# Re-placing node features by TensorE transposes, one ScalarE copy for the extension, and earlier loads of x

## The diff under test

Three things change. The features are put back into the PSUM bank by four transposes of TensorE from `h_nat`, and no longer by a ScalarE copy from `h_ext`. The extension (columns 128 to 191 of `h_ext`) is written for every quad by a ScalarE copy out of PSUM, right behind the copy of the 128 columns; before, that was so for the first quad alone, and GpSimd wrote it from `h_ext` for the 15 others. The semaphore `extended` goes. And the second, third and fourth group of x loads are issued at chunks 262, 268 and 272 instead of 268, 272 and 278.

```diff
-EXTEND_AT = 8
...
-        LOAD_X = {257: range(0, 3), 268: range(3, 8), 272: range(8, 12), 278: range(12, NQ)}
+        LOAD_X = {257: range(0, 3), 262: range(3, 8), 268: range(8, 12), 272: range(12, NQ)}
...
# GpSimd
                 pool.wait_ge(h_ext_ready, n // QCH + 1)
-                if n >= QCH:
-                    pool.wait_ge(extended, n // QCH)
...
-            def extend(u):
-                pool.wait_ge(h_ext_ready, u + 1)
-                nc.gpsimd.tensor_scalar(h_ext[:, QUAD * u:QUAD * u + QUAD, N:EXT], h_ext[:, QUAD * u:QUAD * u + QUAD, 0:EXT - N],
-                                        1.0, None, ALU.mult).then_inc(extended, 1)
...
# ScalarE
                 whole = node_bank(u).rearrange("p (b n) -> p b n", n=N)
-                if u == 0:
-                    nc.scalar.copy(h_ext[:, 0:QUAD, N:EXT], whole[:, :, 0:EXT - N])
-                nc.scalar.copy(h_ext[:, QUAD * u:QUAD * u + QUAD, 0:N], whole).then_inc(h_ext_ready, 1)
+                nc.scalar.copy(h_ext[:, QUAD * u:QUAD * u + QUAD, 0:N], whole)
+                nc.scalar.copy(h_ext[:, QUAD * u:QUAD * u + QUAD, N:EXT], whole[:, :, 0:EXT - N]).then_inc(h_ext_ready, 1)
...
-            def place(u):
-                act.wait_ge(y_rested, u + 1)
-                nc.scalar.copy(node_bank(u).rearrange("p (b n) -> p b n", n=N), h_ext[:, QUAD * u:QUAD * u + QUAD, 0:N])\
-                  .then_inc(placed, 1)
...
# TensorE
+            def place(u):
+                pe.wait_ge(y_rested, u + 1)
+                transposes(u).then_inc(placed, 1)
...
-                for at, do in ((TURN_AT, turn), (NODE_AT, node_products)):
+                for at, do in ((TURN_AT, turn), (NODE_AT, node_products), (PLACE_AT, place)):
...
# VectorE
                     dve.wait_ge(placed, u)
-                    dve.wait_ge(extended, u)
```

More of the change, by code:

```diff
@@ L194, in two_layers @@
             "y_mm", "y_high", "y_rested", "y_mid", "y_split"))
-        placed, pool_diff, copies_counted, stat_squares, extended = (sem(n) for n in (
-            "placed", "pool_diff", "copies_counted", "stat_squares", "extended"))
+        placed, pool_diff, copies_counted, stat_squares = (sem(n) for n in (
+            "placed", "pool_diff", "copies_counted", "stat_squares"))
         diff_ready, abs_ready, prod_ready, taken, counted, kept_ready, shift_mm, shift_ready = (sem(n) for n in (
@@ L515, in _ @@
             for n in range(CHUNKS):
[L516 to L519, removed]
+                u = step_at(n, LOW_AT)
+                if u is not None:
+                    low(u)
                 if n in POWER_AT:
@@ L676, in _ @@
                         sums(part)
-                for at, do in ((NORM_AT, normalise), (EXT_AT, turn_out), (HIGH_AT, high), (MID_AT, middle), (PLACE_AT, place)):
+                for at, do in ((NORM_AT, normalise), (EXT_AT, turn_out), (HIGH_AT, high), (MID_AT, middle)):
                     u = step_at(n, at)
@@ L689, in nodes_out @@
                     act.wait_ge(placed, NQ - 1)
-                    act.wait_ge(extended, NQ - 1)
                 act.wait_ge(weighted, u + 1)
```

## What the kernel has to compute

```python
# x: 64 graphs x 128 nodes x 128 channels; adj: 64 x 128 x 128
h = relu(layernorm(x))
D = abs(h[:, :, None, :] - h[:, None, :, :])          # all pairs of nodes of a graph
t = einsum('bijc,oc->bijo', D, W1) + b1               # 64 outputs
t = leaky((t - mean(t)) / sqrt(var(t) + EPS) * g1 + be1)
A = softmax(where(adj > 0, t @ W2.T + b2, NEG))
y = batchnorm_leaky(einsum('bij,bjc->bic', A, h) @ Wg.T + bg)
x = x + concat([h, y]) @ Wt.T + bt
x = x + graph_attention(relu(layernorm(x)), adj)      # second layer: W, a
```

## Where the time went without the edit

| | before |
|---|---|
| median of 3 runs | 1098.06 us (1096.56 to 1099.72) |
| profiled execution's own time | 1099.72 us |
| its span | 1097.7 us |
| TensorE busy | 1031.8 us (94%) |
| VectorE busy | 1028.4 us (94%) |
| ScalarE busy | 999.3 us (91%) |
| GpSimd busy | 620.0 us (56%) |
| chain that ended last | ACT 34%, DVE 25%, PE 25%, issue 13% |

### One profiled run, no edit

How to read it: one execution, slowest core, us unless ns; L and a number is a source line. 1 busy time by engine, 2 the same in 40 slices (tenths; PEclk the granted TensorE clock), 3 DMA queues, 4 the chain that set the end, 5 groups by cost and what they waited for, 6 DMA issues and landing times.

```text
span 1097.7 us, 17300 instructions
## 1 busy us (share of the span) xinstructions
PE 1031.8 (94%) x6202; PEld 447.4 (41%) x6218; DVE 1028.4 (94%) x1334; ACT 999.3 (91%) x1252; POOL 620.0 (56%) x358
## 2 busy tenths in 40 slices
PE   5998998999999899999999989999999999898997
PEld 2333433433333333333333422333333333367886
DVE  4999999999999999999999988999999999968897
ACT  5898998999999999999999979999999999944997
POOL 5787877878777787887787710222153342321430
PEclk9999999999999999999999989999999999998999
DMA  8343543445444354444545489999999999943012
GB/s 254 136 191 136 199 176 146 190 175 191 172 183 192 136 196 167 185 189 173 202 173 199 167 337 367 360 331 330 335 327 325 335 331 317 337 125 88 20 59 78
DMA packets 99204, 234.12 MB, mean 213 GB/s; under 512 B 9136, under 2 KB 46480, under 8 KB 99120
## 3 DMA queue, kind: packets, MB, share of 16 engines
q1 hardware_dynamic: 88144, 221.35, 55.3%
q0 software_dynamic: 2240, 7.34, 1.9%
q10 hardware_dynamic: 8736, 4.33, 1.4%
HBM read 125.24 MB, written 107.74 MB: 212 GB/s over the span
## 4 chain that ended last, share of the span: by engine, by line
ACT 34%; DVE 25%; PE 25%; issue 13%; POOL 2%; DMA 1%; DVEq 0%; ACTq 0%; POOLq 0%
ACT store L714 15%; DVE store L302 9%; PE psum L823 9%; ACT store L632 6%; PE psum L833 5%; DVE plain_st L1157 5%; PE psum L837 4%; ACT store L644 4%; ACT psum L651 2%; ACT h_nat L596 2%; ACT store L647 2%; PE psum L813 1%; POOL store L302 1%; DVE bst L1341 1%; PE psum L940 1%
## 5 line engine op out<-in xcount | busy, mean ns | idle before, releaser
L823 PE MATMUL psum<-store,w1tt_sb 128*64 128x512 f32 x1792 | 422.0, 599 | 16.0 <-ACT store L632 14.2
L302 POOL TENSOR_TENSOR store<-h_ext 128x2048 f32<-128x2048 f32 (+1 forms) x96 | 386.3, 4026 | 73.1 <-PE psum L823 72.2
L302 DVE TENSOR_TENSOR store<-psum,h_ext 128x2048 f32<-128x2048 f32 x160 | 363.4, 2271 | 0.8 <-ACT h_ext L605 0.7
L632 ACT ACTIVATE store<-store 128x2048 f32<-128x2048 f32 x160 | 306.9, 1938 | 19.3 <-DVE store L302 13.6
L823 PEld LDWEIGHTS psum<-store,w1tt_sb 128*64 128x64 f32 x1792 | 124.9, 137 | 255.6 <-issue 225.3
L714 ACT ACTIVATE store<-store,st 128x1024 f32<-128x1024 f32 x192 | 227.5, 1245 | 0.0
L833 PE MATMUL psum<-store,w_twice 128*64 128x512 f32 x768 | 201.7, 602 | 5.8 <-DVE store L302 3.6
L1157 DVE BATCH_NORM_STATS2 plain_st<-store 128x6 f32<-128x512 f32 x256 | 160.2, 675 | 0.0
L837 PE MATMUL psum<-early 128*64 128x512 bf16 x1152 | 159.0, 382 | 0.0
L302 DVE TENSOR_TENSOR store<-h_ext 128x2048 f32<-128x2048 f32 x64 | 147.5, 2305 | 6.8 <-PE psum L823 6.8
L940 PE MATMUL psum<-store,w_rows 128*32 128x512 f32 x1024 | 137.1, 611 | 4.3 <-ACT store L714 4.3
(11 more groups left out here) (164 smaller groups left out, 1057.1 us busy)
## 6 DMA issues: line engine op xcount, KB each, us to landing
kept_products<-store SPq DMA_DIRECT2D x192, 512.0 KB, 2.9
store<-kept_products SPq DMA_DIRECT2D x192, 512.0 KB, 5.7
early<-score_skew POOLq DMA_DIRECT2D x14, 384.0 KB, 6.9
early<-adj SPq DMA_DIRECT2D x16, 256.0 KB, 3.6
early<-adj_t SPq DMA_DIRECT2D x16, 256.0 KB, 3.6
store<-x ACTq DMA_DIRECT2D x16, 256.0 KB, 3.8
out<-early SPq DMA_DIRECT2D x16, 256.0 KB, 2.3
score_skew<-early POOLq DMA_DIRECT2D x14, 128.0 KB, 5.3
```

The source lines that it names most:

```text
L302: return engine.tensor_tensor(t[:, :, 0:steps, :], nodes.unsqueeze(2).broadcast_to([C, 2, steps, N]), windows(h_ext[:, 2 * c, :], STEP * m ...
L632: nc.scalar.activation(t, t, ACT.Abs).then_inc(abs_ready, 1)
L823: last = nc.tensor.matmul(t[MID * g:MID * g + MID, b, :], w1tt_sb[:, 0:MID], diff[slot][:, g, b * BANK:b * BANK + BANK], start=True, stop= ...
```

## On the chip

The edit cost 0.69% of the run time.

The changed kernel takes 1106.09 us (median of five runs, 1104.12 to 1106.87) against 1098.06 us before: a ratio of 1.0069 (95% interval 1.0057 to 1.0081), slower by about 7.6 us. The ratio rests on all fourteen executions of the changed kernel (1103.98 to 1107.27 us, median 1105.6), which is why it gives a little less than the two medians.

A forecast was written before the change was run, and what follows sets the result against it. TensorE, VectorE and ScalarE were all taken as close to full in the first pass, the binding one moving with time. 1098.1 us + 4.0 (first pass) - 1.5 (end of second pass) = 1100.6 us, between 1094.5 and 1106.

The forecast's parts named there:

- ScalarE's relief: First pass: ScalarE loses a 0.61 us copy and gains a 0.37 us one per quad, giving back perhaps 0.8 us.
- the earlier loads: End of second pass: x loads issued about 5 us earlier end VectorE's 3.73 us wait; -1.5 us net.
- Four transposes cost about 0.66 us of TensorE: First pass: four added transposes per quad take about 0.66 us on TensorE, 9.9 us over 15 quads.
- The stretch up to 230 us: First pass, 30 to 230 us: TensorE is idle for 11.9 us and hides the added transposes.
- the one to 430 us: First pass, 230 to 430 us: some 5.4 quads fall here, half their transposes' time counted, 1.8 us.
- the last one: First pass, 430 to 600 us: TensorE idles only 0.6 us; about 4.6 quads take the transposes in full, 3.0 us.
- this collision: End of second pass: five x loads run beside the skewed-scores load that TensorE's sum needs; 0.5 us taken back.
- the strongest way to a faster kernel: VectorE and ScalarE hold the first pass: transposes cost 0.5 us, relief gives 2, end 3.5; 1093.1 us; faster given 0.20.

## Afterwards

### Why the loss was forecast too small

**The main cause.** In most of the first pass TensorE works almost without a break: in an ordinary quad (the work on four graphs, without layer-norm statistics) it was busy for 37.38 of 37.53 us before. What is put on it there lengthens the quad. With the four transposes per quad alone the kernel was 0.34% slower and its first pass 5.2 us longer; with the extension on ScalarE alone it was 0.19% slower and 1.7 us longer; with both and the old loads it was 0.67% slower (0.55 to 0.80%) and 7.2 us longer. The whole change is 0.69% slower, 7.6 us, with a first pass 7.2 us longer. In the changed kernel the chain that ended last runs over TensorE alone for a whole quad; its share of the lines from 460 to 505 us:

```profile
by line: PE psum L811 46.5%; PE psum L821 27.7%; PE psum L825 20.2%; PE psum L783 3.9%; PE psum L801 2.3%
```

**The prediction** was 1100.6 us, 1094.5 to 1106, slower or within 0.3% at 0.40 each. The median is 1106.09 us, just above the top of that range; 1098.06 times the measured ratio is 1105.6, just below it. The point forecast had the right sign, but the loss of 2.5 us was a third of the measured 7.6. Most of the difference lies in two terms that were forecast as gains: ScalarE's relief (-0.8 us; the extension's copy cost 1.7 us alone and 2.0 on top of the transposes) and the earlier loads (-1.5 us; nothing measured). Point by point:

- *Four transposes cost about 0.66 us of TensorE, where TensorE binds.* Right, a little high: with the transposes alone a quad took 0.57 us more, and TensorE's timeline shows them holding the next product back by 0.58 us. That it is throughput, and not VectorE's wait for the bank, was shown by four more transposes that nobody waited for: 0.43 to 0.45 us more in most ordinary quads and 0.29% slower, while ScalarE kept all its work. The Trainium skill, in TensorE: Matmul & The Clock Gate, Part 4 (PE-mode transpose), puts one transpose (in bf16) at about 275 ns in a kernel. The trace agrees with a median of 273 ns for each, in float32, but that is the length of one from start to end. What four of them took from the row of work was 0.44 to 0.59 us, not 1.09.

- *The stretch up to 230 us hides them, the one to 430 us takes half, and the last one feels them all: 0, 1.8 and 3.0 us.* Close in each part: with the transposes alone the first pass was 0.6 us longer up to 231 us, 1.5 us from there to 424 us and 3.0 us behind it, 5.2 us in all. The early stretch hides most of them because VectorE binds there: an ordinary quad at 113 us grew by 0.58 us, but the quad behind it, which carries layer-norm statistics, shrank by 0.59, and the two together took 80.37 us before and 80.36 with the transposes, with VectorE busy for 80.27 and 80.25 of them. Their sum was the same in all eight kernels. Counting half for the middle stretch was a guess that came out. There one quad with statistics (43.0 us) became 0.57 us shorter with the transposes alone, and did not with the four more that left ScalarE its copy back into the bank; that fits the copy that ScalarE lost, but was not tested by itself.

- *ScalarE's relief gives back 0.8 us.* This is the step that failed most clearly, with the wrong sign. ScalarE has about 0.2 us less of copies per quad (0.61 gone, 0.41 come), but the new copy stands just ahead of the absolute value that TensorE wants next, which then comes 0.26 us later: with the extension's copy alone, TensorE's run of products there took 3.79 us instead of 3.60, the first pass 1.7 us more and the kernel 0.19% more. With a copy of the same size, read from `h_ext`, three chunks later the kernel was unchanged (+0.05%, -0.04 to +0.14%), though ScalarE was then busier than before. The prediction counted the copy's time and not its place.

- *The earlier loads of x gain 1.5 us.* Also wrong: alone they changed nothing (+0.02%, -0.07 to +0.11%). VectorE's wait of 3.73 us for x did go, but the five loads now run beside the last load of skewed scores, and that took 5.8 to 5.9 us in the two kernels with early loads against 3.4 to 4.5 us in the six with late ones. VectorE then waited 3.0 to 3.2 us for the sum that hangs on it. The prediction saw this collision and gave it 0.5 us; the load became about 2 us longer, and that used up the gain. The Trainium skill says in DMA: Bandwidth & Descriptors (Queues, rings and completion order) that each DMA engine alternates between the queues that have work for it, packet by packet, and (Issuing engines are not separate DMA queues) that transfers started by different engines run on the same 16 DMA engines. The slower load agrees with that; no run here shows the alternation itself.

- *In the strongest way to a faster kernel, TensorE does not idle at the end and its clock does not fall: 3.5 us for the end.* The clock did matter there, but for less. Between the last two steps of the second pass in which ScalarE writes `h_nat`, the profiled execution of before had a mean granted clock of 0.79 (from 991 to 995 us it was 0.50, the lower level of 1.2 GHz), and the one of the changed kernel 1.00, which is 2.4 GHz:

```profile
983.03:995.79 12.76, 9.47 (x57) 8.52 (x57) 8.50 (x14) 1.32 (x3) 0.73 (x1) 0.79 0.65 185
```

```profile
988.44:1000.22 11.78, 7.46 (x57) 6.73 (x57) 7.46 (x13) 1.31 (x2) 0.72 (x1) 1.00 0.81 217
```

This stretch took 12.6 to 12.8 us in the three profiled executions with a clock of 0.79 to 0.80, 12.1 in one with 0.86 and 11.2 to 11.4 in the two with 1.00, all six with late loads; with early loads it took 11.8, at 0.86 and at 1.00. Eight products of `early` and `h_nat` near its end took 2.08 us in before and 1.16 in the changed kernel. So the fall cost about 1.3 to 1.6 us where the loads came late. An idle TensorE alone does not account for it: the longest wait in the stretch was 1.96 us before, where the clock fell behind it, and 2.48 us in the changed kernel, where it did not. The changed kernel, 1.0 us shorter here, had lost as much one step earlier (9.79 us against 8.76), as did the same kernel with late loads (9.78); from the same softmax step to the first step of the second layer, before and after, it is 25.0 and 25.1 us.

**What stays open.** What follows the first pass took 453.1 to 455.7 us in the eight profiled executions. The clock in the stretch above makes up to about 1.6 us of that, and why it falls in one execution and not in another is not shown. Nor is it shown why first passes that were 5.2 and 4.5 us longer, with the transposes alone and with the four more, were timed as 3.7 and 3.2 us; the intervals of these times reach up to 5.2 and 4.5 us, and the mean granted clock of the timed runs with the transposes alone was 0.992 to 0.994 against 0.987 to 0.990 before.

### What to carry to other kernels

- Where several engines are over 90% busy, look at the repeating unit too: the start times of one operation that comes once per unit gave its period here to about 0.02 us, and a change shows there when the total time is too noisy. Add up neighbouring units before calling a longer one a loss: a quad that grew by 0.58 us was paid back by the next, where VectorE was the one that never stopped.
- What was added to the engine that never stops cost its time there. What was added to another engine cost nothing, or cost through the one operation behind it that the full engine waits for; moving that copy three chunks later was here worth as much as leaving it to GpSimd.
- A load issued earlier can slow what is under way then. Before moving it, look for a transfer on the path in the same few microseconds.

### What had not been expected of the hardware

Four transposes of 128x128 in float32 behind a product held TensorE for 0.59 us, and four more right behind them for 0.44 us: 0.11 us each in a row, although the record of each is 0.27 us long. And transfers issued a few microseconds apart are not independent: with five loads of 256 KB issued from 982.4 us on, a load of 384 KB issued at 985.2 us took 5.8 us until its result was used, and 3.8 us in the kernel before.
